# Mixture of experts on one core: the next expert's up-projection ahead of this expert's down-projection, and the down-projection finished in quarters

## The chip, the core and the metric

The kernel runs on one core of a Trainium2 chip. The metric is the device time of one execution in microseconds (us), from the host's start of the program to its end; lower is better. TensorE (PE) multiplies, VectorE (DVE) and ScalarE (ACT) work on elements, GpSimd (POOL) issues the indirect DMAs, SyncE (SP) issues plain DMAs. The engines run their own instruction streams in order and meet at semaphores.

## The reference, cut to what matters

Input `x` is (4, 1024, 128), so 4096 tokens of width 128. First comes a layer norm and causal attention of 16 heads of width 8, with residuals. Then a mixture of 8 experts, of which each token uses one, with at most 512 tokens (the capacity) in each expert; a token that finds no room in its first or second choice goes through a shared network of the same form:

```python
h = jax.nn.gelu(jnp.einsum('nh,ehf->enf', xf, w1) + b1[:, None, :], approximate=False)
stack = jnp.einsum('enf,efh->enh', h, w2) + b2[:, None, :]
one_hot_a = jax.nn.one_hot(assign, Ee, dtype=stack.dtype)
y = jnp.einsum('enh,ne->nh', stack, one_hot_a)
y_fb = jax.nn.gelu(xf @ sw1 + sb1, approximate=False) @ sw2 + sb2
y = jnp.where(overflow[:, None], y_fb, y)
```

The hidden width F is 512, all in 32-bit floats, and the result is added to the residual.

## The kernel before

Attention takes the first 640 us or so and isn't touched. After it `project` (output projection, second layer norm, router) and `mixture` run; the change lies in the last part of `mixture`, the loop over the experts.

Ahead of that loop `mixture` chooses the experts and computes the shared network for all tokens (its result is stored to `out` for every token). POOL scatters the normalised rows, with their residual and their token number, into the DRAM array `sorted_rows`, in 32 indirect DMAs (line 1236), so that expert e owns 512 consecutive rows there. ACT then issues the loads of the rows of experts 0 to 3 (`rows_of`, line 1211).

The loop works on one expert at a time in these steps:

- **Transposes** (PE, line 1297): 4 blocks of 128 rows of `xs[:, v]` (v is e modulo 4, `BUFS`) into PSUM bank 6 or 7; ACT copies them to `xsT[:, u]` (u is e modulo 2; line 1334).
- **Up** (`up`, line 1259): 4 chunks of the hidden width into PSUM banks 0 to 3, 4 matmuls of 512 columns, each run as two instructions (32-bit floats). ACT applies Gelu to each chunk into `hid[:, u]` (line 1313), which also frees the bank.
- **Down** (`down`, line 1266): for 4 blocks of 128 rows (quarters), 4 matmuls of 128 columns each, 32 PE instructions in all, into one PSUM bank (4 + u). One semaphore step (`s_yy`) follows the last one.
- **Finish** (`finish`, lines 1342 and 1344): DVE adds the residual to the whole bank (128x512), then the bias (128x512), into `res[:, v]`.
- **Put** (POOL, line 1247): 4 indirect DMAs write the 512 rows to `out` at their token numbers; the first waits for the finish of the whole expert. Rows that hold no token point past the end and are dropped.

PE takes the experts in pairs: transposes of two, up of two, down of two, in a hardware loop of two passes over 4 experts. There are 4 buffers for rows, weights and results. SP refills them for experts 4 to 7: when the down of expert e-4 is done it loads the weights (lines 221 and 222), when all 4 puts of expert e-4 have landed it loads the rows of expert e into the same buffer (line 1211). It does so strictly in the order weights 4, rows 4, weights 5, rows 5, and so on.

Of the kernel before, what the change touches and what calls it, by code (L numbers as in the profile page):

```python
# [5 lines left out]
ALU = mybir.AluOpType  # L6
ACT = mybir.ActivationFunctionType
# [3 lines left out]
U32 = mybir.dt.uint32  # L11

P = 128
# [11 lines left out]
BUFS = 4  # L25
# [202 lines left out]
def wait_apart(eng, sem, value, passed):  # L228


    eng.wait_ge(sem, value)
    eng.sem_inc(passed, 1)
# [930 lines left out]
def mixture(nc, sem, L):  # L1163
# [9 lines left out]
    B, N, S, NT, E, CAP, ROW, D, F, FC, CH = (L[n] for n in "B N S NT E CAP ROW D F FC CH".split())  # L1173
    W = CH * P
    JOBS = N // W
# [3 lines left out]
    with ExitStack() as ctx:  # L1179
# [9 lines left out]
        xs = sb("xs", [P, BUFS, CH, ROW])  # L1189
# [15 lines left out]
        s_xs = [sem(f"s_xs{v}") for v in range(BUFS)]  # L1205
        s_xt, s_xT = sem("s_xt"), sem("s_xT")
        s_put = [sem(f"s_put{v}") for v in range(BUFS)]

        with nc.Block() as block:
            def rows_of(eng, e, v):  # L1210
# [2 lines left out]
            @block.sync  # L1213
            def _(sp):
                for u in range(2):
                    sp.sem_inc(s_out[u], 16)
                with sp.Fori(0, B) as b:
                    for u in range(2):
                        sp.wait_ge(s_res, 2 * b + u + 1)
                        sp.dma_start(out[b].rearrange("(k t p) d -> k p t d", k=2, p=P)[u], res[:, u]).then_inc(s_out[u], 16)  # L1220
                for u in range(2):
                    sp.wait_ge(s_out[u], 16 * (B + 1))
                for e in range(BUFS, E):

                    v = e % BUFS
                    sp.wait_ge(s_yy, JOBS + e - BUFS + 3)
                    load_weights(sp, e, v)
                    sp.wait_ge(s_put[v], 16 * CH * (e // BUFS))
                    rows_of(sp, e, v)

            @block.gpsimd
            def _(pool):
                pool.wait_ge(s_fill, 16)
                pool.wait_ge(s_slot, 1)
                for t in range(NT):
                    pool.indirect_dma_start(out=sorted_rows, out_offset=bass.IndirectOffsetOnAxis(ap=slot[:, t:t + 1], axis=0),  # L1236
                                            in_=rowbuf[:].rearrange("p b t c -> p (b t) c")[:, t], in_offset=None).then_inc(s_sent, 16)
                for u in range(2):
                    pool.wait_ge(s_out[u], 16 * (B + 1))
                last_token = pool.to_reg(N - 1)  # L1240
                with pool.Fori(0, E // BUFS) as k:
                    for v in range(BUFS):
                        for t in range(CH):
                            if t == 0:
                                wait_apart(pool, s_res, JOBS + BUFS * k + v + 1, s_passed_pool)

                            pool.indirect_dma_start(  # L1247
                                out=out.rearrange("b s d -> (b s) d"),
                                out_offset=bass.IndirectOffsetOnAxis(ap=xs[:, v, t, 2 * D:].bitcast(U32), axis=0),
                                in_=res[:, v, t], in_offset=None, bounds_check=last_token, oob_is_err=False).then_inc(s_put[v], 16)  # L1250
                for v in range(BUFS):
                    pool.wait_ge(s_put[v], 16 * CH * (E // BUFS))

            @block.tensor
            def _(pe):
                def up(j, u, w, x):
                    for c in range(FC):
                        pe.wait_ge(s_g, FC * j + c + 1)
                        pe.matmul(psum[:, c], w[:, c * P:(c + 1) * P], x, start=True, stop=True).then_inc(s_h, 1)  # L1259

                def down(j, u, w):
                    pe.wait_ge(s_g, FC * (j + 2))
                    pe.wait_ge(s_add, j + 1)
                    for t in range(CH):
                        for c in range(FC):
                            last = pe.matmul(psum[:, 4 + u, t * P:(t + 1) * P], hid[:, u, c, t * P:(t + 1) * P], w[:, c],  # L1266
                                             start=(c == 0), stop=(c == FC - 1))
                    last.then_inc(s_yy, 1)

                def count_before(n, chosen):  # L1270

                    pe.wait_ge(s_one, n + 1)
                    pe.matmul(psum[:, 6 + n, 0:CHOSEN], before[:], chosen[:].rearrange(flat), start=True, stop=True)
                    pe.matmul(psum[:, 6 + n, CHOSEN:2 * CHOSEN], ones[:], chosen[:].rearrange(flat),
                              start=True, stop=True).then_inc(s_cum, 1)

                pe.sem_inc(s_yy, 2)
                pe.wait_ge(s_shared, 96)
                for u in range(2):
                    up(u, u, sw1_s, xnT[:, 0, u * W:(u + 1) * W])  # L1280
                count_before(0, oneb)
                down(0, 0, sw2_s)
                count_before(1, twob)
                down(1, 1, sw2_s)
                with pe.Fori(1, B) as b:
                    for u in range(2):
                        up(2 * b + u, u, sw1_s, xnT[:, b, u * W:(u + 1) * W])
                    for u in range(2):
                        down(2 * b + u, u, sw2_s)
                with pe.Fori(0, E // BUFS) as k:  # L1290
                    for v0 in range(0, BUFS, 2):
                        e = BUFS * k + v0
                        for u in range(2):
                            pe.wait_ge(s_xs[v0 + u], 16 * (k + 1))
                            pe.wait_ge(s_xT, e + u + 1)
                            for t in range(CH):
                                last = pe.transpose(psum[:, 6 + u, t * P:(t + 1) * P], xs[:, v0 + u, t, 0:D], ident[:])  # L1297
                            last.then_inc(s_xt, 1)
                        for u in range(2):
                            pe.wait_ge(s_ew[v0 + u], 32 * (k + 1))  # L1300
                            pe.wait_ge(s_xT, e + u + 3)
                            up(JOBS + e + u, u, w1_s[:, v0 + u], xsT[:, u])
                        for u in range(2):
                            down(JOBS + e + u, u, w2_s[:, v0 + u])

            @block.scalar
            def _(act):
                def gelu(j, u, bias):
                    for c in range(FC):
                        act.wait_ge(s_h, FC * j + c + 1)  # L1310
                        if c == 0:
                            act.wait_ge(s_yy, j + 1)
                        act.activation(hid[:, u, c], psum[:, c], ACT.Gelu, bias=bias(c)).then_inc(s_g, 1)

                act.sem_inc(s_g, FC)  # L1315
                act.sem_inc(s_xT, 2)
                act.wait_ge(s_shared, 96)

                act.activation(warm[:], sb2_s[:, 0:1], ACT.Exp)  # L1319
                act.wait_ge(s_route, 2)  # L1320
                act.activation(pick[:], gate[:], ACT.Exp).then_inc(s_exp, 1)
                with act.Fori(0, B) as b:
                    for u in range(2):
                        gelu(2 * b + u, u, lambda c: sb1_s[:, c:c + 1])
                act.wait_ge(s_sent, 16 * NT)
                for v in range(BUFS):
                    rows_of(act, v, v)
                with act.Fori(0, E // BUFS) as k:
                    for v0 in range(0, BUFS, 2):
                        e = BUFS * k + v0  # L1330
                        for u in range(2):
                            act.wait_ge(s_xt, e + u + 1)
                            act.wait_ge(s_h, FC * (JOBS + e + u - 1))
                            act.activation(xsT[:, u], psum[:, 6 + u], ACT.Copy).then_inc(s_xT, 1)  # L1334
                        for u in range(2):
                            gelu(JOBS + e + u, u, lambda c: b1_s[:, e + u, c:c + 1])

            @block.vector
            def _(dve):
# [90 lines left out]
                    shared(b)  # L1430
                for u in range(2):
                    dve.wait_ge(s_out[u], 16 * (B + 1))
                with dve.Fori(0, E // BUFS) as k:
                    for v in range(BUFS):

                        dve.wait_ge(s_xs[v], 16 * (k + 1))
                        e = BUFS * k + v
                        finish(JOBS + e, v % 2, v, xs[:, v, :, D:2 * D], b2_s[:, e])


# [26 lines left out]
```

## Time and profile before

| what | us |
|---|---|
| three runs | 824.26, 824.39, 825.68 |
| median | 824.39 |
| span of the profiled execution, first to last instruction | 822.4 |
| expert loop within it, first transpose to last put's issue | 741.8 to 815.5 |

No run time of the profiled execution by itself is given; its span is 2.0 us below the median of the runs, which is what lies before the first and behind the last instruction. In the span PE is busy 83%, DVE 66%, ACT 56% and POOL 27%; these are means over stages with different limits, and the expert loop is read from its own stretch. All times of the rows are counted from the span's start.

### The profile page before, as it was taken

Reading aid. Unit: us, or ns where it says so; the run is one execution under the profiler, and the core shown is the slowest. Engines: PE = TensorE matmul, PEld = TensorE weight load, DVE = VectorE, ACT = ScalarE, POOL = GpSimd, SP = SyncE. Lnnn points to the kernel's source line nnn. Section 1 sums busy time; section 2 is a strip of 40 time slices with the busy share of each in tenths; the row PEclk is TensorE's granted clock in tenths of the full one; section 3 lists DMA queues with packets and bytes.
Section 4 is the critical chain, followed back from the end, with each engine's and each line's share of the span. In section 5 each row is a group of like instructions: output and inputs, shape, how many; then the busy total and the mean of one; then the engine's idle time right before and its main releaser. Section 6 shows DMA issues by size and latency. Waiting matters only on the chain. (4 is left out here: it accounts for less than half of the span.)

```text
span 822.4 us, 16432 instructions
## 1 busy us (share of the span) xinstructions
PE 686.4 (83%) x4276; PEld 319.9 (39%) x4324; DVE 541.7 (66%) x1718; ACT 460.9 (56%) x1002; POOL 224.0 (27%) x329
## 2 busy tenths in 40 slices
PE   0844397999999979999989999999987889968992
PEld 0522021333333323333333333333323766746672
DVE  3998396888888858888868888888500758210111
ACT  1454003777777747767757767767875554323440
POOL 8557000121122111121121221221222001760553
PEclk9976555999999989999999999999998859998996
DMA  6234522010110110210210101200081501443430
GB/s 112 80 140 139 174 86 83 19 55 26 65 57 27 62 63 14 71 38 36 72 45 32 67 24 55 69 5 2 3 210 45 114 1 40 141 136 124 141 108 16
DMA packets 65321, 57.47 MB, mean 70 GB/s; under 512 B 31569, under 2 KB 58962, under 8 KB 62928
## 3 DMA queue, kind: packets, MB, share of 16 engines
q1 hardware_dynamic: 54080, 48.08, 19.0%
q0 software_dynamic: 2560, 6.03, 2.0%
q10 hardware_dynamic: 8592, 2.30, 1.3%
q8 instruction: 40, 0.66, 0.3%
q14 instruction: 49, 0.40, 0.2%
HBM read 34.65 MB, written 21.64 MB: 68 GB/s over the span
## 5 line engine op out<-in xcount | busy, mean ns | idle before, releaser
L818 ACT ACTIVATE probs<-psum 128x512 f32<-128x512 f32 (+3 forms) x768 | 323.5, 498 | 147.7 <-PE psum L728 118.9
L707 PE MATMUL psum<-KS,QS 72*128 72x512 bf16 (+3 forms) x768 | 245.2, 350 | 45.3 <-PEq L293 20.2
L872 DVE CUSTOM_DVE_ANT_0 psum<-psum,causal 128x128 f32<-128x128 f32 (+3 forms) x512 | 246.1, 503 | 39.4 <-PE psum L707 38.2
L728 PE MATMUL psum<-QS,KS 128*128 128x512 bf16 (+3 forms) x720 | 217.8, 330 | 6.4 <-ACT probs L818 5.4
L876 DVE TENSOR_REDUCE firstmax<-psum 128x1 f32<-128x512 f32 x256 | 175.9, 687 | 52.4 <-PE psum L707 51.9
L743 PE MATMUL psum<-probs,VS 128*32 128x512 f32 (+3 forms) x1536 | 166.7, 506 | 8.3 <-issue 7.5
L685 POOL TENSOR_SCALAR_AFFINE_SELECT probs<-probs 128x512 f32<-128x512 f32 x128 | 81.4, 636 | 319.8 <-ACT probs L818 319.8
L728 PEld LDWEIGHTS psum<-QS,KS 128*128 128x128 bf16 x768 | 73.1, 97 | 190.4 <-ACT probs L818 135.9
L707 PEld LDWEIGHTS psum<-KS,QS 72*128 72x128 bf16 x768 | 74.6, 99 | 130.3 <-DVE rowmax L872 42.9
L872 DVE DVE_READ_ACCUMULATOR2_ANT rowmax<- 128x1 f32 x512 | 71.7, 140 | 0.6
L1236 POOL DMA_INDIRECT sorted_rows<-rowbuf,slot x32 | 31.5, 985 | 69.4 <-DVE slot L1427 59.9
L743 PEld LDWEIGHTS psum<-probs,VS 128*32 128x32 f32 x1536 | 30.6, 109 | 46.1 <-issue 33.9
L1342 DVE TENSOR_TENSOR res<-xs,psum 128x512 f32<-128x512 f32 x8 | 5.5, 687 | 62.3 <-PE psum L1266 62.3
L1247 POOL DMA_INDIRECT out_dram<-res,xs x32 | 31.7, 989 | 47.9 <-DVE res L1344 39.4
L834 ACT ACTIVATE mrow<-psum 12x1024 bf16<-12x1024 bf16 x16 | 16.2, 1012 | 46.7 <-PE psum L715 46.5
L446 PE MATMUL psum<-ident,y 128*128 128x128 f32 x32 | 7.7, 394 | 37.4 <-DVE wk_s L424 20.9
L662 POOL TENSOR_SCALAR negm<-rowmax 128x32 bf16<-128x32 f32 x16 | 4.7, 291 | 110.9 <-DVE rowmax L882 110.9
L888 DVE RECIPROCAL rden<-psum 128x16 f32<-128x16 f32 x32 | 7.9, 248 | 40.6 <-PE psum L751 40.6
L1259 PE MATMUL psum<-xsT,w_s 128*128 128x512 f32 x64 | 30.1, 625 | 1.1 <-ACT xsT L1334 1.1
L1259 PE MATMUL psum<-xnT,sw_s 128*128 (+1 forms) x64 | 29.7, 619 | 0.9 <-ACTq L1315 0.9
L1266 PEld LDWEIGHTS psum<-w_s,hid 128*128 128x128 f32 x256 | 29.2, 192 | 1.9 <-issue 1.0
L1266 PEld LDWEIGHTS psum<-sw_s,hid 128*128 128x128 f32 x256 | 29.2, 192 | 1.5 <-issue 1.4
(160 smaller groups left out, 613.3 us busy)
## 6 DMA issues: line engine op xcount, KB each, us to landing
QS<-q_parts SPq DMA_DIRECT2D x48, 192.0 KB
KS<-k_parts SPq DMA_DIRECT2D x48, 192.0 KB
sorted_rows<-empty SPq DMA_DIRECT2D x1, 4112.0 KB, 17.8
w_s<-in_L_ffn_w_dram SPq DMA_DIRECT2D x16, 256.0 KB, 4.6
VS<-v_columns SPq DMA_DIRECT2D x16, 236.0 KB
q_parts<-parts SPq DMA_DIRECT2D x8, 384.0 KB, 2.6
k_parts<-parts SPq DMA_DIRECT2D x8, 384.0 KB, 3.3
v_columns<-vwin SPq DMA_DIRECT2D x8, 334.0 KB, 3.7
```

What stands on the lines that cost most here:

```text
L685: pool.affine_select(out=tri, in_=tri, compare_op=ALU.is_ge, fill=0.0, base=0, pattern=[[0, HG], [1, P]], channel_multiplier=-1).then_inc( ...
L707: pe.matmul(rows[buf][:, 0:w], QS[0:STACK, g, h, qt * P:(qt + 1) * P], KS[0:STACK, g, h, c * 512:c * 512 + w], start=True, stop=True).then ...
L728: pe.matmul(cols[c % COLS][:, 0:n], KS[:, g, h, kt * P:(kt + 1) * P], QS[:, g, h, q0:q0 + n], start=True, stop=True).then_inc(s_cols, 1)
L743: last = pe.matmul(outs[qh][32 * h:32 * h + 32, q0 - qh * HQ:HQ], VS[:, g, kt, h * VW:h * VW + 32], probs[:, r % 4, h, 0:n], start=(kt == ...
L818: act.activation(probs[:, r % 4, h, 0:n], cols[(r * HG + h) % COLS][:, 0:n], ACT.Exp).then_inc(s_exp, 1)
L834: act.activation(mrow[:, g % 2], rows[buf].bitcast(BF16)[0:PARTS * HG], ACT.Copy).then_inc(s_mrow, 1)
L872: dve.tensor_tensor_reduce(tile, tile, causal[:, 512 - n:], 1.0, MASKED, ALU.add, ALU.max, rowmax[:, w, qt, h:h + 1]).then_inc(s_max, 1)
L876: dve.reduce_max(firstmax[:, w, qt - whole, h:h + 1], tile, AX.X).then_inc(s_max, 1)
L1236: pool.indirect_dma_start(out=sorted_rows, out_offset=bass.IndirectOffsetOnAxis(ap=slot[:, t:t + 1], axis=0), in_=rowbuf[:].rearrange("p b ...
L1247: pool.indirect_dma_start(out=out.rearrange("b s d -> (b s) d"), out_offset=bass.IndirectOffsetOnAxis(ap=xs[:, v, t, 2 * D:].bitcast(U32), ...
L1259: pe.matmul(psum[:, c], w[:, c * P:(c + 1) * P], x, start=True, stop=True).then_inc(s_h, 1)
L1266: last = pe.matmul(psum[:, 4 + u, t * P:(t + 1) * P], hid[:, u, c, t * P:(t + 1) * P], w[:, c], start=(c == 0), stop=(c == FC - 1))
```

## The change

Three things are done in the expert loop; everything ahead of it keeps its instructions.

1. **Order on PE and ACT.** The pairs go. PE runs transposes 0, transposes 1, up 0, and then for each expert e: transposes of e+2, up of e+1, down of e. ACT follows: the copy of e+2, then the Gelus of e+1. The loops are written out instead of being hardware loops.
2. **Down in quarters.** Each quarter (128 rows, 4 matmuls) goes to the first 128 columns of PSUM bank 4 or 5 in turn, tells `s_yy_quarter` when it is done, and starts once the residual add of the quarter two before has read that bank (`s_add_quarter`).
3. **Finish and put in quarters.** DVE runs residual add and bias add on 128x128, 64 instructions instead of 16; POOL waits before each of its 32 puts for that quarter's bias add (`s_res_quarter`) instead of once per expert.

SP's order is unchanged; its wait for a down of expert e-4 now counts quarters.

```diff
                     v = e % BUFS
-                    sp.wait_ge(s_yy, JOBS + e - BUFS + 3)
+                    sp.wait_ge(s_yq, CH * (e - BUFS + 1))
                     load_weights(sp, e, v)
                     sp.wait_ge(s_put[v], 16 * CH * (e // BUFS))
                     rows_of(sp, e, v)
...
-                with pool.Fori(0, E // BUFS) as k:
-                    for v in range(BUFS):
-                        for t in range(CH):
-                            if t == 0:
-                                wait_apart(pool, s_res, JOBS + BUFS * k + v + 1, s_passed_pool)
+                for e in range(E):
+                    v = e % BUFS
+                    for t in range(CH):
+                        wait_apart(pool, s_rq, CH * e + t + 1, s_passed_pool)
...
+                def turn_rows(e):
+                    u, v = e % 2, e % BUFS
+                    pe.wait_ge(s_xs[v], 16 * (e // BUFS + 1))
+                    pe.wait_ge(s_xT, e + 1)
+                    for t in range(CH):
+                        last = pe.transpose(psum[:, 6 + u, t * P:(t + 1) * P], xs[:, v, t, 0:D], ident[:])
+                    last.then_inc(s_xt, 1)
...
+                def down_expert(e):
+                    u, v, j = e % 2, e % BUFS, JOBS + e
+                    pe.wait_ge(s_g, FC * (j + 2))
+                    for t in range(CH):
+                        q = CH * e + t
+                        if q < 2:
+                            pe.wait_ge(s_add, JOBS + 2)
+                        else:
+                            pe.wait_ge(s_aq, q - 1)
+                        for c in range(FC):
+                            last = pe.matmul(psum[:, 4 + q % 2, 0:P], hid[:, u, c, t * P:(t + 1) * P], w2_s[:, v, c],
+                                             start=(c == 0), stop=(c == FC - 1))
+                        last.then_inc(s_yq, 1)
+
+                turn_rows(0)
+                turn_rows(1)
+                up_expert(0)
+                for e in range(E):
+                    if e + 2 < E:
+                        turn_rows(e + 2)
+                    if e + 1 < E:
+                        up_expert(e + 1)
+                    down_expert(e)
...
+                def gelu_expert(e):
+                    free = (s_yy, JOBS + e + 1) if e < 2 else (s_yq, CH * (e - 1))
+                    gelu(JOBS + e, e % 2, lambda c: b1_s[:, e, c:c + 1], free)
...
+                def finish_quarter(e, t):
+                    v, q = e % BUFS, CH * e + t
+                    if t == 0:
+                        dve.wait_ge(s_xs[v], 16 * (e // BUFS + 1))
+                    dve.wait_ge(s_yq, q + 1)
+                    dve.tensor_tensor(res[:, v, t], xs[:, v, t, D:2 * D], psum[:, 4 + q % 2, 0:P], ALU.add).then_inc(s_aq, 1)
+                    dve.wait_ge(s_aq, q + 1)
+                    dve.tensor_tensor(res[:, v, t], res[:, v, t], b2_s[:, e], ALU.add).then_inc(s_rq, 1)
```

Two places in the streams of instructions show what moved. The first is PE in the middle of the expert loop. Before, the downs of two experts stand together (each row is one matmul of the program, line 1266), then the transposes of the next two (line 1297), and then the first up (line 1259), which waits for the copy that those transposes feed:

```order
L1266 MATMUL psum<-w_s,hid 128x128 [waits s_add,s_g]
L1266 MATMUL psum<-w_s,hid 128x128 x15
L1297 MATMUL psum<-ident,xs 128x128 [waits s_xT,s_xs2]
L1297 MATMUL psum<-ident,xs 128x128 x3
L1297 MATMUL psum<-ident,xs 128x128 [waits s_xT,s_xs3]
L1297 MATMUL psum<-ident,xs 128x128 x3
L1301 REGISTER_ALU [waits s_ew2]
L1258 REGISTER_ALU [waits s_xT]
L1259 MATMUL psum<-xsT,w_s 128x512 [waits s_g]
```

In the changed kernel the place is the pass of e = 2: transposes of expert 4 (now line 1296), up of expert 3, and the quarters of the down of expert 2 (line 1315).

```order
L1296 MATMUL psum<-ident,xs 128x128 [waits s_xT,s_xs0]
L1296 MATMUL psum<-ident,xs 128x128 x3
L1259 MATMUL psum<-xsT,w_s 128x512 [waits s_g,s_xT,s_ew3]
L1259 MATMUL psum<-xsT,w_s 128x512 [waits s_g] x3
L1315 MATMUL psum<-w_s,hid 128x128 [waits s_add_quarter,s_g]
L1315 MATMUL psum<-w_s,hid 128x128 x3
L1315 MATMUL psum<-w_s,hid 128x128 [waits s_add_quarter]
L1315 MATMUL psum<-w_s,hid 128x128 x3
```

The transposes of expert 4, with their wait for the reloaded buffer 0 (`s_xs0`), now stand in front of up 3 and down 2, and each quarter has a wait of its own.

The second place is the end of POOL's stream, the puts. Before, the wait stands at the first of four puts:

```order
L1241 ISA
L1247 DMA out_dram<-res,xs 4096x128 [waits s_res]
L1247 DMA out_dram<-res,xs 4096x128 x3
L231 REGISTER_ALU
L1247 DMA out_dram<-res,xs 4096x128 [waits s_res]
```

In the changed kernel all 32 are written out.

```order
L1232 UNCONDITIONAL_BRANCH [waits barrier_Pool_Activation_PE_DVE_SP_gather]
L1237 DMA sorted_rows<-rowbuf,slot 8192x257 [waits s_slot,s_fill]
L1237 DMA sorted_rows<-rowbuf,slot 8192x257 x31
L1247 DMA out_dram<-res,xs 4096x128 [waits s_out1,s_out0,s_res_quarter]
L1247 DMA out_dram<-res,xs 4096x128 [waits s_res_quarter] x31
```

Each put now waits for one quarter; their number and order are the same.

## Rows read from the trace of the kernel before

**Rows 1.** Chain of waits, 800 to 823 us: start, duration (us), what.

```profile
804.64 0.76 issue
805.40 0.98 POOL out_dram L1247
...
814.47 0.98 POOL out_dram L1247
```

**Rows 2.** Timeline of PE, expert loop: start, us, instructions [idle before, what ended it].

```profile
741.82 1.11 PE L1297 MATMUL psum<-ident,xs 128*128 128x128 f32 x4 [9.82 <-DMA xs<-sorted_rows]
...
744.24 8.67 PE L1259 MATMUL psum<-xsT,w_s 128*128 128x512 f32 x16
752.75 7.31 PE L1266 MATMUL psum<-w_s,hid 128*128 128x128 f32 x64
759.90 1.04 PE L1297 MATMUL psum<-ident,xs 128*128 128x128 f32 x8
761.26 7.13 PE L1259 MATMUL psum<-xsT,w_s 128*128 128x512 f32 x16 [0.33 <-ACT xsT L1334]
768.22 7.31 PE L1266 MATMUL psum<-w_s,hid 128*128 128x128 f32 x64
775.37 1.05 PE L1297 MATMUL psum<-ident,xs 128*128 128x128 f32 x8
776.84 7.13 PE L1259 MATMUL psum<-xsT,w_s 128*128 128x512 f32 x16 [0.42 <-ACT xsT L1334]
...
799.28 7.31 PE L1266 MATMUL psum<-w_s,hid 128*128 128x128 f32 x64
```

**Rows 3.** Chain of waits, 741 to 761 us.

```profile
743.21 0.12 issue
...
760.06 0.45 PE psum L1297 x4
```

**Rows 4.** Timeline of VectorE, the last two finishes.

```profile
803.05 0.69 DVE L1342 TENSOR_TENSOR res<-xs,psum 128x512 f32<-128x512 f32 x1 [10.37 <-PE psum L1266]
803.89 0.69 DVE L1344 TENSOR_TENSOR res<-res,b_s 128x512 f32<-128x512 f32 x1 [0.15 <-DVE res L1342]
806.62 0.69 DVE L1342 TENSOR_TENSOR res<-xs,psum 128x512 f32<-128x512 f32 x1 [2.04 <-PE psum L1266]
```

**Rows 5.** Groups of VectorE by shape: count | busy us, mean ns | idle before.

```profile
L892 DVE TENSOR_TENSOR attn<-psum,rden 128x128 f32 x24 | 7.0, 291 | 3.5 <-DVE rden L888 0.5
```

**Rows 6.** Timeline of POOL, some of the puts.

```profile
762.80 0.98 POOL L1247 DMA_INDIRECT out_dram<-res,xs  x1 [0.30 <-issue]
764.09 0.98 POOL L1247 DMA_INDIRECT out_dram<-res,xs  x1 [0.30 <-issue]
...
776.93 1.03 POOL L1247 DMA_INDIRECT out_dram<-res,xs  x1 [0.30 <-issue]
```

**Rows 7.** Timeline of VectorE beside the put at 776.93.

```profile
776.41 0.69 DVE L1344 TENSOR_TENSOR res<-res,b_s 128x512 f32<-128x512 f32 x1 [0.15 <-DVE res L1342]
```

**Rows 8.** Timeline of SyncE's DMA issues, weights and rows of expert 4.

```profile
756.58 0.36 SPq L221 DMA_DIRECT2D w_s<-in_L_ffn_w_dram  x1
...
765.06 0.37 SPq L1211 DMA_DIRECT2D xs<-sorted_rows  x1
```

**Rows 9.** Line 1211, the load of expert 7's rows (787 to 789 us).

```profile
DMA to landing us min/median/max: 3.8/3.8/3.8
```

**Rows 10.** Line 1211, all eight loads of rows (690 to 823 us).

```profile
DMA to landing us min/median/max: 3.8/4.7/6.8
```

**Rows 11.** Line 1247, two puts beside loads of rows and weights (783 to 785 us).

```profile
DMA to landing us min/median/max: 3.7/4.0/4.3
```

**Rows 12.** Timeline of PE ahead of the layer norm's transposes, 640 to 650 us.

```profile
645.19 1.97 PE L1096 MATMUL psum<-ident,rowbuf 128*128 128x128 f32 x8 [2.69 <-ACT rowbuf L1142]
```

**Rows 13.** Stretches: us, busy of PE, PEld, DVE, ACT, POOL (count), clock, DMA, GB/s.

```profile
641.50:645.00 3.50, 1.00 (x10) 0.76 (x7) 3.02 (x17) 1.72 (x5) 0.00 (x0) 1.00 0.71 223
645.00:648.50 3.50, 3.31 (x16) 3.31 (x17) 3.14 (x19) 2.29 (x5) 0.00 (x0) 0.52 0.89 268
...
741.80:747.50 5.70, 5.28 (x12) 2.98 (x13) 0.00 (x0) 1.88 (x3) 0.00 (x0) 0.50 0.71 231
747.50:752.70 5.20, 5.20 (x13) 2.28 (x12) 0.00 (x0) 3.94 (x6) 0.00 (x0) 1.00 0.01 3
```

More of the change, by code:

```diff
@@ L1207, in mixture @@
         s_put = [sem(f"s_put{v}") for v in range(BUFS)]
+        s_yq, s_aq, s_rq = sem("s_yy_quarter"), sem("s_add_quarter"), sem("s_res_quarter")
         with nc.Block() as block:
@@ L1240, in _ @@
                 last_token = pool.to_reg(N - 1)
-                with pool.Fori(0, E // BUFS) as k:
-                    for v in range(BUFS):
-                        for t in range(CH):
-                            if t == 0:
-                                wait_apart(pool, s_res, JOBS + BUFS * k + v + 1, s_passed_pool)
[L1247 to L1250, printed above, removed]
+                for e in range(E):
+                    v = e % BUFS
+                    for t in range(CH):
+                        wait_apart(pool, s_rq, CH * e + t + 1, s_passed_pool)
+                        pool.indirect_dma_start(
+                            out=out.rearrange("b s d -> (b s) d"),
+                            out_offset=bass.IndirectOffsetOnAxis(ap=xs[:, v, t, 2 * D:].bitcast(U32), axis=0),
+                            in_=res[:, v, t], in_offset=None, bounds_check=last_token, oob_is_err=False).then_inc(s_put[v], 16)
                 for v in range(BUFS):
@@ L1289, in _ @@
                         down(2 * b + u, u, sw2_s)
[L1290 to L1304, printed above, removed]
+                def turn_rows(e):
[5 more added lines that the diff above has]
+                    last.then_inc(s_xt, 1)
@@ new lines, in up_expert @@
+                def up_expert(e):
+                    u, v = e % 2, e % BUFS
+                    pe.wait_ge(s_ew[v], 32 * (e // BUFS + 1))
+                    pe.wait_ge(s_xT, e + 3)
+                    up(JOBS + e, u, w1_s[:, v], xsT[:, u])
+                def down_expert(e):
[11 more added lines that the diff above has]
+                        last.then_inc(s_yq, 1)
@@ L1306, in _, with gelu @@
+                turn_rows(0)
[7 more added lines that the diff above has]
+                    down_expert(e)
             @block.scalar
             def _(act):
-                def gelu(j, u, bias):
+                def gelu(j, u, bias, free):
                     for c in range(FC):
@@ L1311, in gelu @@
                         if c == 0:
-                            act.wait_ge(s_yy, j + 1)
+                            act.wait_ge(*free)
                         act.activation(hid[:, u, c], psum[:, c], ACT.Gelu, bias=bias(c)).then_inc(s_g, 1)
@@ L1323, in _ @@
                     for u in range(2):
-                        gelu(2 * b + u, u, lambda c: sb1_s[:, c:c + 1])
+                        gelu(2 * b + u, u, lambda c: sb1_s[:, c:c + 1], (s_yy, 2 * b + u + 1))
                 act.wait_ge(s_sent, 16 * NT)
@@ L1327, in _, with copy_rows @@
                     rows_of(act, v, v)
[L1328 to L1336, printed above, removed]
+                def copy_rows(e):
+                    u = e % 2
+                    act.wait_ge(s_xt, e + 1)
+                    act.wait_ge(s_h, FC * (JOBS + e - 1))
+                    act.activation(xsT[:, u], psum[:, 6 + u], ACT.Copy).then_inc(s_xT, 1)
+                def gelu_expert(e):
+                    free = (s_yy, JOBS + e + 1) if e < 2 else (s_yq, CH * (e - 1))
+                    gelu(JOBS + e, e % 2, lambda c: b1_s[:, e, c:c + 1], free)
+                copy_rows(0)
+                copy_rows(1)
+                gelu_expert(0)
+                for e in range(E):
+                    if e + 2 < E:
+                        copy_rows(e + 2)
+                    if e + 1 < E:
+                        gelu_expert(e + 1)
             @block.vector
@@ L1432, in _ @@
                     dve.wait_ge(s_out[u], 16 * (B + 1))
[L1433 to L1438, printed above, removed]
+                def finish_quarter(e, t):
[6 more added lines that the diff above has]
+                    dve.tensor_tensor(res[:, v, t], res[:, v, t], b2_s[:, e], ALU.add).then_inc(s_rq, 1)
+                for e in range(E):
+                    for t in range(CH):
+                        finish_quarter(e, t)
 _INS = ['L0_attn_x', 'L0_attn_ln_w', 'L0_attn_ln_b', 'L0_attn_wq', 'L0_attn_wk', 'L0_attn_wv', 'L0_attn_wo',
```

## The prediction

> **What bounds the kernel now.** I read the chain of waits from its end, then the timelines of PE, DVE, POOL and SP in the expert loop, then the landing times of the loads. The chain's last link is POOL: the last eight puts start at 805.40 and follow each other until 814.47, one every 9.07/7 = 1.30 us, and then 822.4 − 814.47 = 7.9 us remain to the end [rows 1]. I take that tail, and the 2.0 us between span and median, as unchanged. The eight puts wait for the whole finish of expert 6, and that for PE. Behind the first transposes PE is nearly gapless: an up takes (768.22 − 761.26)/2 = 3.48 us, a down (806.62 − 803.05 between the two finishes) 3.57, four transposes 0.45, and per pair PE waits 0.33 to 0.42 for ACT's copy [rows 2 to 4]. So today PE sets when the last puts begin, and POOL's pace sets the rest. Two resources have room: POOL, with 8 puts = 10.4 us in a pair of 15.5 us, and the loads of rows for experts 4 to 7, which today come long before PE asks.
>
> **The change part by part.**
>
> *The last puts start earlier.* Before, the down of expert 6 starts at 799.28 and the first put at 805.40, 6.12 later. That is 3.77 from the start of the down to DVE (3.57 and 0.20 of latency), two 128x512 instructions with 0.15 between, and 0.82 from DVE's end (804.58) to the put [rows 1, 2, 4]. After, the first quarter counts: 3.57/4 + 0.20 = 1.09; a 128x128 add of this kind takes 0.29 [rows 5], so 0.29 + 0.15 + 0.29 more gives 1.82; with 0.82 the put starts **2.64 us** after the down. This saves 3.48 us. The later quarters come every 0.89 us, faster than POOL's 1.30, so the eight puts still run at POOL's pace (the last quarter is ready 7.05 − 0.89 + 2.64 = 8.8 us after down 6 starts, the eighth put's turn comes at 2.64 + 9.07 = 11.7). DVE needs 0.29 + 0.15 + 0.29 = 0.73 per quarter and keeps up. The puts of expert 5 are done before, since its down starts a down and an up (7.05 us) earlier and four puts take 5.2.
>
> *The copy waits go, a set of transposes moves ahead.* PE starts up 0 at 744.24 as before. Up 0 and up 1 ended at 752.75; now transposes 2 stand between them, for which the rows have landed (DMA is idle from 747.5 on [rows 13]), so down 0 starts at 752.75 + 0.45 = 753.20. From there the period without any wait is 0.45 + 3.48 + 3.57 = 7.50 us per expert. Down 6 would start at 753.20 + 6 × 7.50 − 0.45 (no transposes in the last pass) = 797.75, 1.53 earlier than before. With the 3.48 this would be −5.0 us: 819.4. ACT's copy of e+2 comes ahead of the Gelus of e+1, 0.6 us against a period of 7.5, and the banks it delays are wanted only behind a down.
>
> *The transposes of e+2 now wait for rows that aren't there yet.* This is the term that decides. Rows of expert 4 go into the buffer of expert 0, so they need all four puts of expert 0 landed. Counted from the start of down 0: first put 2.64, fourth put 2.64 + 3 × 1.296 = 6.53; from the fourth put's start to SP's issue of the load it is 765.06 − 762.80 = 2.26 [rows 6, 8], so 8.79; the load takes 3.8 when no other load runs beside it [rows 9], so 12.59; PE starts 0.12 after a landing [rows 3]: **12.71 us**. PE arrives at transposes 4 after down 0, transposes 3, up 2 and down 1: 3.57 + 0.45 + 3.48 + 3.57 = **11.07 us**. It stalls 1.64 us, and up 3 and down 2, which need nothing from those rows, are queued behind it. For transposes 5 the same 12.71 counts from down 1, which the stall didn't delay, and PE now arrives at 11.07 + 1.64: no stall. Transposes 6 count from down 2, behind the stall: 1.64 again; 7: none. In total **3.3 us are given back**: down 2 starts at 753.20 + 12.71 + 0.45 + 3.48 = 769.84, down 4 at 786.48, and down 6 after 3.57 + 0.45 + 3.48 + 3.57 + 3.48 more, at 801.03, later than before. First put 803.67 against 805.40: **−1.73 us**.
>
> For the load I take 3.8, not the median 4.7 of all eight [rows 10]: the slower ones ran beside other loads, and now weights 5 are asked for 2.4 us after rows 4 (when down 1 is done) and not right behind them. The upper end is 0.9 more, twice. The weights of expert 4 are issued 3.8 us after down 0 starts, as before (756.58 against 752.75) [rows 2, 8], and move beside the second and third put; puts beside loads land in 3.7 to 4.3 [rows 11], which for the third put (start 5.24, at most 9.5) could exceed 8.79 by 0.7 but is likelier hidden by the fourth. On SP the load of rows 4 stands ahead of weights 5, as before; nobody waits for those weights before up 5.
>
> *Waits and written-out loops.* PE has 32 waits on the add of two quarters before. That add ends 0.20 + 0.29 = 0.5 us after its quarter, against 0.89 until it is asked for: nothing, unless a passed wait itself costs; the nearest row is a wait that was really pending, 0.33 [rows 2], and some six quarter waits lie behind the last stall on the path: 0 to 2.0 us. A wait can't gain time. I take 0. POOL has a wait at each put; the put at 764.09 had one (first put of expert 1, its finish long done) and its gap is the same 0.30 [rows 6]: 0. The hardware loop's end cost PE 0.42 − 0.33 = 0.09 [rows 2], gone but under the stalls.
>
> *DVE beside POOL.* A put that started at 776.93, while a bias add was running (776.41 to 777.10), took 1.03 and not 0.98 [rows 6, 7]. Now every expert has four bias adds of 0.29 in every 0.89 us, so a third of the 16 puts on the path (4, 4 and 8) start inside one: 5 × 0.05 = **+0.25 us**.
>
> Sum: −1.73 + 0.25 = −1.5, so 824.39 − 1.5 = **822.9**.
>
> **The rivals.** *No stall* (819.6): the rows come in time and the whole 5.0 stays, less 0.25. For it speaks nothing in the rows; it needs 1.6 us out of a chain of which 8.0 us are POOL's pace, a put's landing and a load alone.
>
> *The clock falls in the stalls* (slower). In the profile PE's clock fell to 1.2 GHz (0.50) around 645 us after PE had been idle for 2.69 us, and stood at 0.52 of 2.4 GHz for the next 3.5 us [rows 12, 13]; behind waits of 0.33 to 0.42 it stayed at 1.00. A stall of 1.64 lies between. If it decides the other way, PE runs at half clock behind each of the two stalls for some 3.5 us and loses 0.48 × 3.5 = 1.7 us each, all on the path (up 3 and down 2, up 5 and down 4). The price at the loop's start agrees: up 0 and 1 took 8.51 and not 6.96, 1.55 more, starting at half clock. One fall gives 824.6, two give 822.9 + 3.4 = **826.3**. Against it: PE is gapless on both sides of the stall, while around 642 us it was busy 1.00 of 3.50 us.
>
> *POOL blocked by DVE.* If a put that starts inside a bias add waited for its end, up to 0.29 each, five puts would cost up to 1.5 instead of 0.25: 824.2; were all sixteen caught, 16 × 0.29 = 4.6 on −1.7: 827.3. Against it the put at 776.93, whose bias add ran for 0.17 more; it lost 0.05. The Trainium skill, "SBUF — State Buffer", section "Who interferes with whom", says that a VectorE instruction with two SBUF inputs, as the bias add is, contends with a GpSimd instruction that reads SBUF, and that the later one blocks fully until the first has ended. By that rule this rival would hold; the trace shows a delay of the sign, at 0.05 us, but no full block.
>
> *Small costs add up*: loads of 4.7 us (+1.8) or quarter waits (up to +2.0): 823.9 to 826.7. *The change doesn't do what it says*: the streams show the new order and the waits, so this is left at nothing.
>
> **How the numbers follow.** The forecast has 0.60, with its own range 822.0 to 824.0. 0.2% is 1.65 us, about what a measurement of this kernel can tell from no change, and the forecast lies just inside it (822.74 is the border), so I split it 0.29 faster and 0.31 within. No stall 0.07, faster. The clock 0.14: 0.07 for one fall (within), 0.07 for two (slower). POOL blocked 0.06: 0.03 within, 0.03 slower. Small costs 0.13: 0.07 within, 0.06 slower. Faster 0.36, within 0.48, slower 0.16. The range leaves out no stall at its lower end and the worst of the slower cases at its upper end: 821.0 to 826.2.
>
> **What would show it.** Right: the timeline of PE has a wait for the load of rows of about 1.6 us ahead of transposes 4 and 6 and next to none ahead of 5 and 7; PE ends the last down near 808.2, later than before (806.6); the first of the last eight puts starts near 803.7, the last near 812.7; the put's first gap behind its down is 2.6 us. Wrong: no wait there, the clock below 1.00 behind a stall, puts more than 1.3 us apart in the last eight, or down pairs that take clearly more than 7.15 us with quarter waits in them.

## The result, and the profile after

| | before | changed |
|---|---|---|
| median of 13 runs each, us | 825.69 | 823.65 |
| ratio of the changed kernel to before, 95% interval | | 0.9978 (0.9969 to 0.9987) |
| span of the profiled execution, us | 822.4 | 822.5 |
| first transposes of the loop to the last put's start, us | 814.47 − 741.82 = 72.65 | 814.60 − 743.41 = 71.19 |

By the ratio the change is faster by 1.8 us (1.1 to 2.6). The two profiled spans look equal because the stages ahead of the loop, which have the same instructions, ended 1.6 us later in the profiled execution of the changed kernel. Counted from the first transposes the loop is 1.46 us shorter; the prediction's sum was 1.48. That count is used for all kernels below. "Transposes 4" stands for the transposes of expert 4, and so on.

The timeline of PE in the changed kernel, with the rows that answer to [rows 2] (line 1296 transposes, 1259 up, 1315 down):

```profile
743.41 1.12 PE L1296 MATMUL psum<-ident,xs 128*128 128x128 f32 x4 [10.16 <-DMA xs<-sorted_rows]
...
754.57 3.73 PE L1315 MATMUL psum<-w_s,hid 128*128 128x128 f32 x32
758.14 0.60 PE L1296 MATMUL psum<-ident,xs 128*128 128x128 f32 x4
758.58 3.60 PE L1259 MATMUL psum<-xsT,w_s 128*128 128x512 f32 x8
762.01 3.73 PE L1315 MATMUL psum<-w_s,hid 128*128 128x128 f32 x32
767.16 0.66 PE L1296 MATMUL psum<-ident,xs 128*128 128x128 f32 x4 [1.41 <-DMA xs<-sorted_rows]
767.65 3.60 PE L1259 MATMUL psum<-xsT,w_s 128*128 128x512 f32 x8
771.09 3.73 PE L1315 MATMUL psum<-w_s,hid 128*128 128x128 f32 x32
774.66 0.64 PE L1296 MATMUL psum<-ident,xs 128*128 128x128 f32 x4
...
784.53 0.66 PE L1296 MATMUL psum<-ident,xs 128*128 128x128 f32 x4 [2.22 <-DMA xs<-sorted_rows]
...
792.03 0.60 PE L1296 MATMUL psum<-ident,xs 128*128 128x128 f32 x4
...
802.90 7.31 PE L1315 MATMUL psum<-w_s,hid 128*128 128x128 f32 x64
```

The copy waits are gone, and two new waits stand there: 1.41 us ahead of the transposes of expert 4 (767.16) and 2.22 ahead of those of expert 6 (784.53), both ended by the load of rows; experts 5 (774.66) and 7 (792.03) wait for nothing. Down 6 starts 59.49 us after the first transposes; before it was 799.28 − 741.82 = 57.46.

Part of the chain of waits shows whose wait the first one is (it answers to [rows 1, 3]):

```profile
761.13 2.25 DMA out_dram<-res,xs
763.38 0.02 issue
763.39 3.72 DMA xs<-sorted_rows
767.11 0.04 issue
767.16 0.66 PE psum L1296 x4
```

From the fourth put of expert 0 to its landing 2.25 us, at once SP's load of the rows of expert 4, 3.72 us, then PE.

VectorE and POOL at the end of the loop:

```profile
804.07 0.29 DVE L1472 TENSOR_TENSOR res<-xs,psum 128x128 f32<-128x128 f32 x1 [3.78 <-PE psum L1315]
804.39 0.29 DVE L1474 TENSOR_TENSOR res<-res,b_s 128x128 f32<-128x128 f32 x1
```

```profile
805.49 0.98 POOL L1247 DMA_INDIRECT out_dram<-res,xs  x1 [2.16 <-DVE res L1474]
...
808.07 1.04 POOL L1247 DMA_INDIRECT out_dram<-res,xs  x1 [0.30 <-issue]
...
810.70 1.01 POOL L1247 DMA_INDIRECT out_dram<-res,xs  x1 [0.30 <-issue]
...
814.60 0.98 POOL L1247 DMA_INDIRECT out_dram<-res,xs  x1 [0.30 <-issue]
```

The first of the last eight puts starts 805.49 − 802.90 = 2.59 us behind its down (before 6.12), and the eight take the same pace: (814.60 − 805.49)/7 = 1.30 us. So the quarters gave 3.5 us at the end, and the two stalls, less what the order gains, took 2.0 of it: down 6 comes that much later.

### The profile page after: what moved, and what is told of

Its sections match the earlier page's. It is cut to its first block and busy times, and to the rows that moved or that the text cites. A ratio compares the mean times of both kernels' runs of the same rounds, so it can differ in the third digit from the quotient of the medians.

```text
span 822.5 us, 16398 instructions
## 1 busy us (share of the span) xinstructions
PE 690.5 (84%) x4324; PEld 317.9 (39%) x4324; DVE 549.6 (67%) x1766; ACT 460.6 (56%) x1002; POOL 223.7 (27%) x329
## 5 line engine op out<-in xcount | busy, mean ns | idle before, releaser
L728 PE MATMUL psum<-QS,KS 128*128 128x512 bf16 (+3 forms) x768 | 235.3, 334 | 9.4 <-ACT probs L818 5.2
L1472 DVE TENSOR_TENSOR res<-xs,psum 128x128 f32<-128x128 f32 x32 | 9.2, 287 | 56.4 <-PE psum L1315 56.4
```

The source lines that it names most:

```text
L728: pe.matmul(cols[c % COLS][:, 0:n], KS[:, g, h, kt * P:(kt + 1) * P], QS[:, g, h, q0:q0 + n], start=True, stop=True).then_inc(s_cols, 1)
```

## The experiments

The theory is that of the prediction: quarters start the puts 3.5 us sooner; the order of PE saves 1.5 us more; and the reuse of the row buffers behind the puts gives 3.3 us back as stalls, because the transposes stand ahead of work that is ready. The rivals are that the order or the quarters alone make the gain, that the stall comes from something else than the reuse, and that the clock or POOL set the price.

| kernel | loop, us | against before | ratio of runs, 95% interval |
|---|---|---|---|
| before | 72.65 | | |
| the change | 71.19 | −1.46 | 0.9978 (0.9969 to 0.9987) |
| quarters, old order | 68.86 | −3.79 | 0.9949 (0.9934 to 0.9964) |
| new order, whole experts | 85.14 | +12.49 | 1.0141 (1.0123 to 1.0159) |
| new order, whole experts, own buffers | 70.78 | −1.87 | 0.9970 (0.9959 to 0.9982) |
| transposes behind the up | 67.28 | −5.37 | 0.9936 (0.9920 to 0.9951) |
| the change, own buffers | 67.25 | −5.40 | 0.9937 (0.9923 to 0.9952) |
| halves instead of quarters | 75.63 | +2.98 | 1.0041 (1.0027 to 1.0055) |
| rows ahead of weights on SP | 70.98 | −1.67 | 0.9989 (0.9979 to 0.9998) |

"Loop" is from the first transposes to the last put's start in each profiled execution. The kernels were timed in three groups, each against runs of the kernel before in its own group.

**Quarters in the old order.** Only the order on PE (and ACT) is put back:

```diff
-                turn_rows(0)
-                turn_rows(1)
-                up_expert(0)
-                for e in range(E):
-                    if e + 2 < E:
-                        turn_rows(e + 2)
-                    if e + 1 < E:
-                        up_expert(e + 1)
-                    down_expert(e)
+                for e in range(0, E, 2):
+                    for step in (turn_rows, up_expert, down_expert):
+                        step(e)
+                        step(e + 1)
```

> The change with its quarters, but PE and ACT in the old order of pairs (transposes of two experts, up of two, down of two), written out. My theory: the quarters alone start the last eight puts 3.5 us earlier and no wait for rows comes up, since PE asks for the rows of expert 4 only 22.6 us after down 0 starts, against 12.7 until they are there; less 0.25 for puts beside bias adds: 3.2 us faster than the kernel before, ratio 0.996, faster than the whole change. Rival (the new order is what gains, the quarters only cost waits): ratio 1.000 or above. Rival (POOL's pace takes it back): ratio 0.999.

Measured 0.9949. In its timeline PE waits for no rows behind the first two sets. The only gaps left are 0.30 us ahead of each later pair of ups; they stand where the kernel before waited for ACT's copy, though this profile puts them down to "issue". The first put of expert 6 (802.18) follows its down by 2.59:

```profile
775.89 1.04 PE L1296 MATMUL psum<-ident,xs 128*128 128x128 f32 x8
777.23 7.11 PE L1259 MATMUL psum<-xsT,w_s 128*128 128x512 f32 x16 [0.30 <-issue]
...
799.59 7.31 PE L1315 MATMUL psum<-w_s,hid 128*128 128x128 f32 x64
```

Half of the change alone is worth more than the whole. Both rivals fall. It gained 0.6 us more in the loop than expected: hardly anything was lost to puts beside bias adds (the last eight keep 1.30 us), and down 6 came 0.3 earlier (799.59 − 742.42 = 57.17). Of that, 0.18 lies in the three gaps, which were 0.33, 0.42 and 0.33; perhaps the written-out loops do it, which no run shows apart.

**The new order with whole experts.** Down, finish and puts are as before the change:

```diff
                 def down_expert(e):
+                    down(JOBS + e, e % 2, w2_s[:, e % BUFS])
...
-                        wait_apart(pool, s_rq, CH * e + t + 1, s_passed_pool)
+                        if t == 0:
+                            wait_apart(pool, s_res, JOBS + e + 1, s_passed_pool)
```

> The new order of PE and ACT alone; down, finish and puts by whole experts as before. My theory: the first put of an expert starts 6.1 us after its down instead of 2.6, so the rows of expert 4 are there 16.2 us after down 0 starts and PE asks at 11.1: a stall of 5.1 us ahead of transposes 4 and of transposes 6, none ahead of 5 and 7, and the last puts start 6.1 us behind down 6: 8.7 us slower, ratio 1.0106; if the clock falls behind stalls of this length, up to 1.7 us more for each, ratio up to 1.015. Rival (the order gains by itself, 1.5 us): ratio 0.998.

Measured 1.0141, at the upper end of the theory. The stalls are those expected, 5.05 and 4.89 us, and the ups behind them are slow:

```profile
771.00 1.12 PE L1297 MATMUL psum<-ident,xs 128*128 128x128 f32 x4 [5.05 <-DMA xs<-sorted_rows]
771.91 5.79 PE L1260 MATMUL psum<-xsT,w_s 128*128 128x512 f32 x8
...
793.60 1.12 PE L1297 MATMUL psum<-ident,xs 128*128 128x128 f32 x4 [4.89 <-DMA xs<-sorted_rows]
794.51 4.74 PE L1260 MATMUL psum<-xsT,w_s 128*128 128x512 f32 x8
```

The stretches of that kernel (columns as in [rows 13]) show why: the clock was granted at 0.50, the lower level of 1.2 GHz, behind both.

```profile
769.50:776.30 6.80, 5.30 (x10) 2.72 (x11) 0.00 (x0) 1.97 (x3) 2.95 (x3) 0.50 0.57 177
776.30:781.00 4.70, 4.70 (x36) 3.98 (x35) 0.00 (x0) 1.37 (x2) 0.00 (x0) 1.00 0.26 91
793.40:796.80 3.40, 3.20 (x7) 1.93 (x8) 0.00 (x0) 0.93 (x2) 1.97 (x2) 0.50 0.49 152
```

From the late transposes to the next down it takes 6.54 and 5.49 us, against 3.87 without a stall (758.35 to 762.22), so the clock cost 2.7 and 1.6 us here. In the change the clock stayed at 1.00 behind both stalls:

```profile
767.00:771.00 4.00, 3.84 (x12) 2.02 (x13) 0.00 (x0) 2.54 (x4) 1.97 (x2) 1.00 0.56 171
784.50:788.50 4.00, 3.97 (x13) 2.06 (x14) 0.00 (x0) 2.66 (x4) 1.20 (x2) 1.00 0.46 149
```

So the clock rival is real, behind stalls of 5 us, but it played no part in the change's profile. The order without the quarters loses 12.5 us in the loop.

**The same with a row buffer for each expert.** On top of the previous edit, no load waits for a put:

```diff
-        xs = sb("xs", [P, BUFS, CH, ROW])
+        xs = sb("xs", [P, E, CH, ROW])
...
-                    sp.wait_ge(s_put[v], 16 * CH * (e // BUFS))
-                    rows_of(sp, e, v)
+                    rows_of(sp, e, e)
...
+                    if e >= BUFS:
+                        dve.wait_ge(s_put[v], 16 * CH)
```

> The new order of PE and ACT alone, with down, finish and puts by whole experts, and a row buffer for each expert so that no load waits for a put. My theory: this is the order's own gain with its stalls taken away: down 6 starts 1.5 to 1.9 us earlier counted from the first transposes, the last puts follow 6.1 us behind it as before: ratio 0.998. Rival (the order gains nothing, the whole gain of the better versions is the quarters): ratio 1.000.

Measured 0.9970. Taking the reuse away turns a loss of 1.4% into a gain of 0.3%: the stalls of 5 us, and the clock with them, were due to it. The loop is 1.87 us shorter; its last down pair and its last put start at

```profile
796.88 7.31 PE L1266 MATMUL psum<-w_s,hid 128*128 128x128 f32 x64
```

```profile
812.05 0.98 POOL L1247 DMA_INDIRECT out_dram<-res,xs  x1 [0.30 <-issue]
```

that is 55.61 and 70.78 us after the first transposes (741.27), against 57.46 and 72.65. This is the order's own gain, and the rival, no gain, falls.

**Transposes behind the up.** The change with one step moved on PE, and its copy on ACT:

```diff
                 for e in range(E):
-                    if e + 2 < E:
-                        turn_rows(e + 2)
                     if e + 1 < E:
                         up_expert(e + 1)
+                    if e + 2 < E:
+                        turn_rows(e + 2)
                     down_expert(e)
```

> The whole change, with one step moved: the transposes of expert e+2 stand behind the up of e+1 instead of ahead of it (and the copy behind the Gelus). My theory: PE now asks for the rows of expert 4 at 3.57 + 3.48 + 0.45 + 3.57 + 3.48 = 14.6 us after down 0 starts, when they have been there for 1.8 us; both stalls go and the whole gain stays: 4.8 us faster than the kernel before, ratio 0.994, last down ends near 804.9 if the loop starts at 741.8. Rival (the wait only moves, to the copy or to a later load): ratio 0.998 as with the change itself.

Measured 0.9936: 0.6% faster than before and clearly faster than the change. No transposes wait any more (those of expert 4 at 769.12, of 6 at 784.01), and PE runs from up 0 to the last down without a gap:

```profile
769.12 0.60 PE L1296 MATMUL psum<-ident,xs 128*128 128x128 f32 x4
769.55 3.74 PE L1315 MATMUL psum<-w_s,hid 128*128 128x128 f32 x32
...
784.01 0.60 PE L1296 MATMUL psum<-ident,xs 128*128 128x128 f32 x4
...
798.90 7.31 PE L1315 MATMUL psum<-w_s,hid 128*128 128x128 f32 x64
```

The last down pair starts 55.59 us after the first transposes (743.31): the 3.9 us between this and the change's 59.49 are the two stalls. (Counted from the end of the down before, 762.01 + 3.57 and 778.57 + 3.57, the change's transposes 4 and 6 come 1.58 and 2.39 us late; the idle time in the rows is 0.17 less, since the rows of these downs last 3.73 us and not 3.57.)

**The change with a row buffer for each expert.**

```diff
-        xs = sb("xs", [P, BUFS, CH, ROW])
+        xs = sb("xs", [P, E, CH, ROW])
...
-                    sp.wait_ge(s_put[v], 16 * CH * (e // BUFS))
-                    rows_of(sp, e, v)
+                    rows_of(sp, e, e)
```

> The whole change, but the rows of each expert have a buffer of their own, so the loads for experts 4 to 7 wait for nothing but the down that SP waits for anyway (for the weights); DVE waits for the old puts before it reuses a result buffer. My theory: the stalls come from the reuse of the row buffers behind the puts; here the rows of expert 4 are there about 9 us after down 0 starts, PE asks at 11.1: no stall, 4.8 us faster than before, ratio 0.994, the same as with the transposes moved. Rival (the stall is the load itself or PE's order, not the puts): stalls of 1 us or more stay, ratio 0.997 to 0.998.

Measured 0.9937, loop 67.25 us, the same as with the transposes moved. PE's order is that of the change, and the transposes of expert 4 follow down 1 at once:

```profile
762.58 3.73 PE L1314 MATMUL psum<-w_s,hid 128*128 128x128 f32 x32
766.15 0.60 PE L1295 MATMUL psum<-ident,xs 128*128 128x128 f32 x4
```

Two different ways of taking away the wait give the same time, so the stalls come from the loads' wait for the puts, and no other wait took their place. The parts add up: the quarters' −3.79 and the order's −1.87 make −5.66, of which some 0.3 us may be counted in both (see the quarters above), against −5.40 here; with the stalls' 3.97 us given back that is −1.43, near the change's −1.46.

**Halves instead of quarters.** Down, finish and the waits of the puts in steps of 256 rows:

```diff
-                        q = CH * e + t
+                        q = 2 * e + t // 2
...
-                        last.then_inc(s_yq, 1)
+                        if t % 2 == 1:
+                            last.then_inc(s_yq, 1)
...
-                        wait_apart(pool, s_rq, CH * e + t + 1, s_passed_pool)
+                        if t % 2 == 0:
+                            wait_apart(pool, s_rq, 2 * e + t // 2 + 1, s_passed_pool)
```

> The change in halves (256 rows) instead of quarters: down, residual add, bias add and the wait of the puts. My theory: the first put comes 3.57/2 + 0.20 + 0.42 + 0.03 + 0.42 + 0.81 = 3.7 us behind its down instead of 2.6, so each step of the loop puts, load, transposes is 1.1 us longer: stalls of 2.5 us ahead of transposes 4 and 2.5 to 3.3 ahead of 6, none ahead of 5 and 7, and the last puts start 1.1 us later behind down 6: 3.2 us slower than the change, ratio to before 1.002 with the clock at full speed throughout. If the clock falls behind stalls of this length, 1.7 us more for each: ratio 1.004 to 1.006. Rival (the stall does not depend on when the first put starts): ratio 0.999.

Measured 1.0041 (1.0027 to 1.0055), which is where the theory puts one fall of the clock, and the trace has one stall with a fall and one without:

```profile
765.83 0.66 PE L1297 MATMUL psum<-ident,xs 128*128 128x128 f32 x4 [2.60 <-DMA xs<-sorted_rows]
766.33 5.29 PE L1260 MATMUL psum<-xsT,w_s 128*128 128x512 f32 x8
...
785.17 0.66 PE L1297 MATMUL psum<-ident,xs 128*128 128x128 f32 x4 [2.53 <-DMA xs<-sorted_rows]
785.66 3.60 PE L1260 MATMUL psum<-xsT,w_s 128*128 128x512 f32 x8
```

```profile
766.80:770.20 3.40, 3.40 (x6) 1.34 (x5) 0.00 (x0) 1.70 (x3) 0.99 (x2) 0.50 0.28 100
...
785.10:789.00 3.90, 3.83 (x12) 2.02 (x13) 0.00 (x0) 2.53 (x4) 1.97 (x2) 1.00 0.45 140
```

Behind the stall of 2.60 us the clock fell to 0.50 and the up took 771.46 − 766.33 = 5.13 us instead of 3.44, 1.7 more; behind the stall of 2.53 it stayed at 1.00. The profiled execution, 826.02 us, was the fastest of the six (the median is 827.67); what the clock did behind the stalls of the others isn't recorded. The first put came 3.8 us behind its down (755.89 against 752.06) and the first stall grew by 1.2 us, as the chain says.

**Rows ahead of weights on SP.**

```diff
-                    load_weights(sp, e, v)
                     sp.wait_ge(s_put[v], 16 * CH * (e // BUFS))
                     rows_of(sp, e, v)
+                    load_weights(sp, e, v)
```

> The change with one swap on SP: for experts 4 to 7 the load of rows is issued before the two loads of weights. My theory: no weights are in flight beside the puts any more, so the fourth put is 2.3 us ahead of the load of rows for both stalls (in the change it was 2.3 ahead of transposes 4 and 3.2 ahead of 6), but the weights now follow the rows at once and the load takes 4.3 to 4.7 us instead of 3.7: both stalls about 2.0 to 2.3, ratio 0.998 as the change. Rival (the 3.2 has nothing to do with the weights): stall ahead of 6 near 2.9, ratio 0.999.

The stalls are 1.72 and 1.49 us, which is 1.89 and 1.65 counted from the end of the down before, less than the 2.0 to 2.3 expected: the load took 4.0 and 3.8 us, not 4.3 to 4.7. The second stall is the point: in the change, weights 6 were asked for at 774.85, while expert 2's puts ran, and the load of rows went out at 780.71, 3.18 us behind the fourth put (777.53); here it goes out 2.33 us behind it. SyncE and the fourth put of expert 2 in the change:

```profile
774.85 0.34 SPq L221 DMA_DIRECT2D w_s<-in_L_ffn_w_dram  x1
775.23 0.44 SPq L222 DMA_DIRECT2D w_s<-in_L_ffn_w_dram  x1
780.71 0.37 SPq L1212 DMA_DIRECT2D xs<-sorted_rows  x1
```

```profile
777.53 0.98 POOL L1247 DMA_INDIRECT out_dram<-res,xs  x1 [0.31 <-issue]
```

and POOL's fourth put of expert 2 and SyncE's issue in this experiment:

```profile
776.60 0.98 POOL L1247 DMA_INDIRECT out_dram<-res,xs  x1 [0.31 <-issue]
```

```profile
778.93 0.37 SPq L1212 DMA_DIRECT2D xs<-sorted_rows  x1
```

So the longer landing goes with the weights in flight. The change's first round fits: its weights were asked for just as far ahead of the fourth put (758.40 and 761.13), but they had landed by 761.9, 3.1 us after the second of them was issued, and the load followed the put by 2.26; in the second round the weights took 4.9 us, until 780.1. Why they took longer there no run shows. The time doesn't tell the two orders apart: 0.9989 and 0.9978 have intervals that overlap.

**Without the bias add.** One instruction of each quarter's finish is left out:

```diff
-                    dve.wait_ge(s_aq, q + 1)
-                    dve.tensor_tensor(res[:, v, t], res[:, v, t], b2_s[:, e], ALU.add).then_inc(s_rq, 1)
...
-                        wait_apart(pool, s_rq, CH * e + t + 1, s_passed_pool)
+                        wait_apart(pool, s_aq, CH * e + t + 1, s_passed_pool)
```

> The change without the bias add of the experts (the second instruction of each quarter's finish), which this kernel leaves out, so that no two-input instruction of VectorE runs beside the puts. My theory: the first put stands 0.32 us nearer to its down (2.3), both stalls shrink by 0.32, and the last eight puts keep their pace of 1.29 to 1.30 us, since beside bias adds only two of the eight took 0.03 to 0.06 longer. Rival (VectorE blocks POOL): the pace falls visibly below 1.29.

One execution, 822.06 us; read for its rows. The first put of expert 6 follows its down by 802.94 − 800.68 = 2.26 us, as expected. The stalls are 1.11 and 1.83 us, shorter by 0.30 and 0.39, and the last eight puts run from

```profile
802.94 0.98 POOL L1247 DMA_INDIRECT out_dram<-res,xs  x1 [2.16 <-DVE res L1472]
...
811.96 0.98 POOL L1247 DMA_INDIRECT out_dram<-res,xs  x1 [0.30 <-issue]
```

at 9.02/7 = 1.289 us each, against 1.301 with the bias adds. VectorE beside POOL costs 0.09 us in eight puts.

## Why the prediction came out

The forecast was 822.9 us, 1.5 below the median then known; measured are 1.8 us by the runs and 1.46 in the loop. In shares it is 0.22% (0.13 to 0.31), just past the border of 0.2%; the forecast, 0.18%, lay just short of it, with 0.36 for faster and 0.48 for within. On which side of that border so small a gain falls is luck. The absolute time, 823.65, is 0.75 above the forecast; the kernel before has a median of 825.69 in 13 runs, 1.3 above the 824.39 that the forecast started from.

- **The last puts.** Predicted 2.64 us behind the down, measured 2.59 (the gap between VectorE's two adds is 0.03, not 0.15; the first add starts 0.08 later than taken). The 3.5 us that this saves are what the quarters give in the old order too.
- **The order.** Predicted −1.5 us at down 6 without stalls, measured −1.85 and −1.91 in the two kernels with this order and no stalls (whole experts, and quarters, each with own buffers), −1.87 with the transposes behind the up. An up with no wait ahead of it lasts 762.01 − 758.58 = 3.43 us, not the 3.48 taken from pairs.
- **The stall ahead of transposes 4.** Predicted 12.71 us from down 0, measured 767.16 − 754.57 = 12.59; late by 1.58, predicted 1.64. Transposes 5 and 7 don't wait, as predicted.
- **The stall ahead of transposes 6.** Predicted 1.64, measured 2.39, and 784.53 − 771.09 = 13.44 us from down 2. This step failed: the fourth put's landing was taken as 2.26 in both rounds, and a delay by weights in flight was put on the third put and held to be hidden by the fourth. In the second round the load went out 3.18 us behind the fourth put; with the weights moved behind the rows it was 2.33. The third put landed in 3.4 us, at 779.65, and wasn't the last to land.
- **Quarter waits on PE** were taken as nothing and cost nothing: a down with them lasts 758.14 − 754.57 = 3.57 us, as before.
- **VectorE beside POOL** was taken as 0.25 us and is about 0.1: mis-sized. Its rival, a full block, falls: the put at 808.07 began with 0.18 us of a bias add to go (807.96 to 808.25) and took 0.06 longer, that at 810.70 began with 0.16 to go and took 0.03 longer. No put was blocked in full, though the prediction cites a rule by which it would be; the measurement decides. The Trainium skill, "SBUF — State Buffer", section "Who interferes with whom", also says of such an add that it takes only the read side of the shared ports, while the writing of descriptors needs the write side (marked there as inferred). The 0.012 us per put agree with that reading as far as the missing block goes; what makes the 0.03 and 0.06 us no run shows.
- **The clock** stayed at 1.00 behind both stalls of the change. The rival's price, 1.7 us for one fall, was measured at 1.7 in the kernel with halves and at 2.7 and 1.6 with whole experts. In the profiled loops the clock stayed up behind stalls of 1.11 to 2.53 us and fell behind those of 2.60, 4.89 and 5.05.

Step by step through the loop the change differs from the working by −0.22 us at down 0, −0.12 at transposes 4, +0.73 at transposes 6, −0.11 from there to down 6, −0.05 at the first of the last puts and −0.21 over the eight. They cancel to 0.02; that the sum is so much closer than its terms is luck. Two side sums of the prediction are off and change nothing: 3.89 + 2.26 + 3.8 us of pace, landing and load make 9.95 and not 8.0, and two downs take 7.14 and not 7.05, so the last quarter is ready at 8.9 and not 8.8, still ahead of 11.7.

What the change left on the table is the 3.9 us of its stalls. The version with the transposes behind the up has the pipeline and the quarters without them: 0.9936 (0.9920 to 0.9951).

## What to carry to other kernels

When a software pipeline moves a step ahead, count for the moved step how long its own input takes around the loop of buffers (here puts, landing, load: 12.6 us) against how late the engine now asks for it (11.0 us); what is queued behind the wait pays, though it needs nothing from it. A step can be early enough to hide its consumer's wait and still stand behind the work that is ready: moving the transposes behind the up brought the loop's gain from 1.46 to 5.37 us. And split the producer of the slow chain first: the quarters were worth twice the reordering.

## What was not expected of the hardware

In one kernel PE's clock fell to 0.50 behind an idle time of 2.60 us and not behind one of 2.53, with the same work on both sides; it fell 1.0 us after PE had gone on (1.00 until 766.75, 0.50 from 767.0). The idle time alone doesn't decide: at the end of the kernel before, PE's last matmul ends at 799.28 + 7.31 = 806.59, and the clock falls about 2.4 us later, sooner than the 2.53 us that it stood through in the other kernel:

```profile
808.00:809.00 1.00, 0.00 (x0) 0.00 (x0) 0.15 (x1) 0.00 (x0) 1.00 (x1) 0.99 0.17 66
809.00:810.00 1.00, 0.00 (x0) 0.00 (x0) 0.00 (x0) 0.00 (x0) 0.69 (x2) 0.50 0.17 66
```

What does decide no run shows.

And a put that ran beside loads of weights took 3.2 us instead of 2.3 until the load behind it went out, though it moves only 64 KB.
